# A deformable cross-attention and mixture-of-experts kernel: the bias product of the head moved, and the order tables written anew

## The chip, the cores and the metric

One Trainium2 chip, 8 cores. Each core runs the same program on its own eight of the 64 batch elements and exchanges nothing with the others. The time is the device time in microseconds (us) of the slowest core. A core has five engines, each with its own instruction stream: PE (TensorE, matmuls), DVE (VectorE), ACT (ScalarE), POOL (GpSimd) and SP (SyncE, which here only issues loads and stores). They are ordered against each other by semaphores alone.

## What is computed

Cross attention of 256 query rows (x, normalised) on 120 context rows, 16 heads of 16, where each head reads the context at 5 positions only. The positions come from a product of the queries (the offsets), and keys and values are interpolated linearly there. Behind it stands a router over 8 experts of which each row uses the two best. Both halves add to x. Cut from the reference:

```python
off = jnp.einsum('bqd,ed->bqe', Qp, Woff) + boff        # Qp: queries with their bias
sign_lens = (1 - mask).sum(-1).astype(jnp.float32) - 1.0
loc_x = jnp.mod(ref + off + loc, sign_lens[:, None, None, None])
...
sk = 0.5 * (w0 * _gather_pad0(Kh, i0) + w1 * _gather_pad0(Kh, i1))
sv = 0.5 * (w0 * _gather_pad0(Vh, i0) + w1 * _gather_pad0(Vh, i1))
attn = jax.nn.softmax(jnp.einsum('bhqd,bhqkd->bhqk', Qh / math.sqrt(HD), sk), axis=-1)
ctx = jnp.einsum('bhqk,bhqkd->bhqd', attn, sv)
...
x = x + _L0_xattn_ref(ctx_1024, ctx_1024, _layernorm(x, axis=-1), mask_BxS2_if0, ...)
x = x + _L0_ffn_ref(_layernorm(x, axis=-1), ...)        # top 2 of 8 experts
```

## The kernel before, in words

A core goes through its batch elements 0 to 7, whose stages overlap. For one batch element:

- **Normalise and transpose.** DVE takes statistics of x, POOL the inverse deviation, DVE writes xn (L1160). PE transposes it into the PSUM bank misc[1] (`x_transpose`, L1700), ACT copies it out as xn_t (L970).
- **Positions.** PE multiplies xn_t by wpos (`offsets`, L1723, into misc[1]). DVE adds base and takes the remainder (z, L1180 to L1205), ACT and DVE cut the result into three bf16 parts (below, ix_hi, ix_mid on ACT; rest, ix_lo on DVE).
- **Keys and values.** PE multiplies the context by a matrix of differences into misc[0] (L1712), ACT copies it (dctx_t, L982), PE multiplies by the weights into misc[1] (`keys_values`, L1730), DVE writes dkv (L1222).
- **Queries.** DVE and POOL split xn_t (upper, L1172; xn_lo), PE does 12 matmuls in two halves (L1746), ACT writes q_x in four pieces (L1015).
- **Gathers.** The 5 x 4 pairs of offset and head group are 20 units, done two at a time (a pair). A unit is a clip function of its positions, 128 x 1024, times dkv. For a *ramped* unit SP fetches the positions to all partitions (512 KB, L735, six buffers) and ACT makes the function in two passes (`relu`, L946, and `cap`, L952). For a *direct* unit PE spreads the positions (L1613) and DVE clips (L1140). `gather` (L1632) is 8 matmuls for each unit, into gather_ps[0] or [1]. ACT copies the pair out, or DVE does and multiplies it by q_x.
- **Attention.** PE scores (L1673), DVE and ACT the softmax; PE spreads the probabilities (`weights`, L1654), DVE multiplies the gathered values (prod_v, L1290), POOL adds; PE projects (L1687).
- **Experts.** PE transposes (`moe_transpose`, L1757) into expert_ps[0], ACT copies (mx_t, L1039), PE routes (L1766), then the gate's turn and bias products (L1777, L1783) and the expert products in groups of six (L1809).

The order on every engine is set by two tables of numbers, PLAN (for all batch elements) and DIFFER (by batch element). They give each stage a moment, in quarter steps. `schedule()` sorts them, and each engine runs through the moments and issues what is due, within one moment in a fixed sequence of stages:

```python
for s in MOMENTS:
    for b, n in due("spread", s):
        ...
    for b, m in due("gather", s):
        gather(b, 2 * m)
        gather(b, 2 * m + 1)
```

So one number moved changes the place of a stage on its engine; the semaphores are unchanged by it.

In the head, before this loop, PE does the product of the query and offset weights (L1818, into misc[0]), the bias product (L1823, into misc[1]) and the product that counts the valid rows (L1828, into expert_ps[0]). DVE's `setup_positions` adds boff to the bias product (bpos, L1441), makes base from it (L1443) and then the lengths (lens, L1446 to L1451). boff comes by six small loads that ACT's queue issues (L933). x_transpose of batch 0 writes the bank that bpos reads, and waits for it.

## Time and profile before

| | |
|---|---|
| median of 3 runs | 392.2 us (391.81 to 393.01) |
| profiled execution | 390.03 us |
| its span, slowest core | 388.4 us (cores 384.4 to 388.4) |
| PE busy | 334.9 us, 86% |
| DVE busy | 330.8 us, 85% |
| ACT busy | 280.6 us, 72% |
| POOL busy | 213.6 us, 55% |

The span runs from the first to the last instruction of the slowest core; 1.63 us of the execution lie around it. The profiled execution lies 2.17 us below the median of the runs. Busy shares are averages over the span; from the first microseconds, in which everything waits for loads, to the last 40, in which ACT does little, the engines change places.

### The profile page before, as it was taken

The page shows a single profiled execution, that of the slowest core. Times are in us where ns is not written, and L with a number is a line of the kernel's source. Part 1 is how long each engine was busy: PE and PEld are TensorE (multiplying, and loading weights), DVE is VectorE, ACT ScalarE, POOL GpSimd, SP SyncE. Part 2 cuts the span into 40 slices and gives each one's busy share as a digit, 9 for nine tenths or more (in the row PEclk, how much of TensorE's full clock was granted, in tenths as well). Part 3 has the DMA queues.
Part 4 walks back from the last instruction along what each step waited for, and adds up shares of the span by engine and source line. Part 5 has one row for each costly group of instructions (what it writes and reads, how often), then busy time and mean ns, then how long its engine had stood idle before and what let it go on. Part 6 is the DMA issues. An engine that isn't in the chain of part 4 may idle for free.

```text
span 388.4 us, 10349 instructions; the slowest of 8 cores (384.4 to 388.4 us)
## 1 busy us (share of the span) xinstructions
PE 334.9 (86%) x3006; PEld 216.5 (56%) x3006; DVE 330.8 (85%) x743; ACT 280.6 (72%) x400; POOL 213.6 (55%) x199
## 2 busy tenths in 40 slices
PE   2466788689999999999999998999988999878894
PEld 2343345344556565766666666566654665646773
DVE  3498997999899999989999989879879789988753
ACT  1129999999898979897889798989998681220220
POOL 3020196209717566668176856970576648667435
PEclk9999999999999999999999999999989999998989
DMA  6579689869859985947377938775887500200000
GB/s 168 128 190 279 156 245 328 212 171 258 209 163 212 206 234 159 240 140 241 93 230 198 259 84 246 234 188 182 256 180 213 150 8 15 76 8 28 0 30 27
DMA packets 29518, 64.50 MB, mean 166 GB/s; under 512 B 7078, under 2 KB 16022, under 8 KB 29464
## 3 DMA queue, kind: packets, MB, share of 16 engines
q1 hardware_dynamic: 28650, 63.82, 59.7%
q8 instruction: 26, 0.43, 0.5%
q14 instruction: 28, 0.23, 0.2%
q10 hardware_dynamic: 814, 0.02, 0.1%
HBM read 59.96 MB, written 2.49 MB: 161 GB/s over the span
## 4 chain that ended last, share of the span: by engine, by line
PE 48%; DVE 19%; issue 14%; DMA 7%; ACT 6%; POOL 2%; ACTq 1%; DVEq 1%; SPq 1%; POOLq 0%
PE expert_ps L1809 13%; PE gather_ps L1632 11%; DVE clip_d L1140 4%; PE misc L1673 4%; PE spread_ps L1613 4%; PE misc L1687 3%; PE misc L1654 3%; DVE prod_v L1290 3%; DMA gathered<-in_we 3%; DMA clip_r<-units_ix 3%; PE spread_ps L1809 2%; PE misc L1730 2%; PE misc L1723 2%; ACT q_x L1015 2%; PE misc L1746 2%
## 5 line engine op out<-in xcount | busy, mean ns | idle before, releaser
L946 ACT ACTIVATE clip_r<-clip_r,cons 128x1024 f32<-128x1024 f32 x96 | 108.6, 1150 | 3.7 <-DMA clip_r<-units_ix 3.7
L952 ACT ACTIVATE clip_r<-clip_r 128x1024 f32<-128x1024 f32 x96 | 99.5, 1058 | 1.2
L864 POOL TENSOR_TENSOR sum_v<-sum_v,prod_v 128x512 f32<-128x512 f32 x56 | 73.3, 1318 | 33.0 <-DVE prod_v L1290 32.3
L1140 DVE TENSOR_SCALAR clip_d<-spread_ps 128x1024 f32<-128x1024 f32 x64 | 77.7, 1214 | 5.1 <-PE spread_ps L1613 4.8
L1632 PE MATMUL gather_ps<-clip_r,dkv 128*32 128x256 f32 x768 | 58.4, 389 | 7.2 <-ACT clip_r L952 4.2
L1809 PE MATMUL expert_ps<-we_hi,mx_lo 128*128 128x512 f32 x104 | 46.6, 448 | 1.7 <-DVE logits L1349 0.8
L856 POOL TENSOR_TENSOR gathered<-gathered,q_x 128x512 f32<-128x512 f32 x24 | 32.0, 1337 | 28.3 <-ACT gathered L963 28.3
L1613 PE MATMUL spread_ps<-pos,spread 128*128 128x256 bf16 x256 | 39.0, 274 | 7.6 <-DVE clip_d L1140 7.2
L1290 DVE TENSOR_TENSOR prod_v<-misc,gathered 128x512 f32<-128x512 f32 x56 | 38.3, 684 | 5.9 <-PE misc L1654 5.3
L1809 PE MATMUL expert_ps<-we_lo,mx_hi 128*128 128x512 f32 x104 | 42.2, 406 | 0.0
L1809 PE MATMUL expert_ps<-we_hi,mx_hi 128*128 128x512 f32 x104 | 42.1, 405 | 0.0
L1632 PE MATMUL gather_ps<-clip_d,dkv 128*32 128x256 f32 x512 | 40.2, 379 | 1.0 <-DVE clip_d L1140 0.7
L1423 DVE SCALAR_TENSOR_TENSOR acc<-expert_ps,gate,acc 128x256 f32<-128x256 f32 x68 | 32.5, 481 | 8.6 <-PE expert_ps L1809 3.9
L1236 DVE TENSOR_TENSOR gathered<-gather_ps,q_x 128x512 f32<-128x512 f32 x56 | 38.1, 681 | 1.9 <-PE gather_ps L1632 1.7
L878 POOL TENSOR_TENSOR stream<-stream,part 128x512 f32<-128x512 f32 x16 | 21.0, 1311 | 26.9 <-ACT part L1058 26.1
L1613 PEld LDWEIGHTS spread_ps<-pos,spread 128*128 128x128 bf16 x256 | 21.8, 98 | 24.8 <-issue 22.0
L1632 PEld LDWEIGHTS gather_ps<-clip_r,dkv 128*32 128x32 f32 x768 | 18.7, 108 | 30.0 <-issue 25.4
L1654 PE MATMUL misc<-pr_part,weigh 128*128 128x256 bf16 x140 | 27.3, 277 | 3.7 <-DVE prod_v L1290 2.8
L1809 PEld LDWEIGHTS expert_ps<-we_hi,mx_lo 128*128 128x128 f32 x104 | 20.1, 194 | 10.7 <-issue 7.1
L1632 PEld LDWEIGHTS gather_ps<-clip_d,dkv 128*32 128x32 f32 x512 | 17.4, 110 | 12.0 <-issue 2.2
L1809 PEld LDWEIGHTS expert_ps<-we_hi,mx_hi 128*128 128x128 f32 x104 | 20.2, 195 | 4.8
L1673 PE MATMUL misc<-gathered,cons 128*32 128x160 f32 x512 | 22.3, 312 | 0.2
...
## 6 DMA issues: line engine op xcount, KB each, us to landing
...
```

The source lines that it names most:

```text
L864: nc.gpsimd.tensor_tensor(s, s, prod_v[:, (m - HP) % VB, :], ALU.add).then_inc(sum_v_done[m % HP], 1)
L946: nc.scalar.activation(clip_of(b, u), clip_of(b, u), ACT.Relu, bias=rowc(R_RAMP), scale=-1.0).then_inc(relu_done, 1)
L952: nc.scalar.activation(clip_of(b, u), clip_of(b, u), ACT.Relu, bias=1.0, scale=-1.0).then_inc(cap_done, 1)
L1140: nc.vector.tensor_scalar(clip_of(b, u), spread_ps[:, :], 0.0, 1.0, ALU.max, ALU.min).then_inc(bound_done, 1)
L1236: nc.vector.tensor_tensor(flat(gathered[b.par][:, 2 * m:2 * m + 2, :]), gather_ps[m % 2][:, :], flat(keyed(b, m)), ALU.mult).then_inc(keye ...
L1290: nc.vector.tensor_tensor(into, weights_ps(b, m), flat(gathered[b.par][:, 2 * m:2 * m + 2, :]), ALU.mult).then_inc(prod_v_done, 1)
L1423: nc.vector.scalar_tensor_tensor(acc[:, t, :], product, gate[:, t, e:e + 1], acc[:, t, :], ALU.mult, ALU.add).then_inc(expert_done, 1)
L1613: mm = nc.tensor.matmul(spread_ps[:, j * Q:(j + 1) * Q], spread[:, GH * ROW_UNITS.index(u) + j, :], pos[b.par][:, :], start=True, stop=True)
L1632: mm = nc.tensor.matmul(gather_ps[u // 2 % 2][32 * j:32 * j + 32, u % 2 * Q:(u % 2 + 1) * Q], dkv[b.par][:, 32 * h:32 * h + 32], clip_of(b ...
L1654: mm = nc.tensor.matmul(weights_ps(b, m)[:, u % 2 * Q:(u % 2 + 1) * Q], weigh[:, u % HG, :], pr_part[:, :, u // HG, :], start=True, stop=True)
L1673: mm = nc.tensor.matmul(misc[1][32 * g:32 * g + 32, 0:NK * QR], score_w[:, g % 2, r, :], gathered[b.par][:, :, r * QR:(r + 1) * QR].rearra ...
L1809: mm = nc.tensor.matmul(job_ps(b, j), xs[:, d, t * P:(t + 1) * P], ws[:, d, EJ * c * OUT_D:EJ * (c + 1) * OUT_D], start=(n == 1), stop=(n ...
```

## The change

The bias product goes to gather_ps[1], a bank that the gathers use later. Both small products move into a stage of their own, setup_products, with a moment in the table, behind x_transpose of batch 0, which no longer waits for bpos. `setup_positions` does the four operations on the lengths first. All numbers of PLAN and DIFFER are new, so the order changes on all five engines; the amount of work is the same. Line numbers rise by 2 on DVE, ACT and SP, and by 10 for most of PE's.

```diff
     0: {
-        "setup_keep": -59.5, "setup_positions": -58.75, "setup_positions_out": -60, "setup_queries": -55.25,
...
+        "setup_parts": -44, "setup_keep": -59, "setup_products": -59.75, "setup_positions": -58, "setup_positions_out": -59.75,
...
             def setup_positions():
-                dve.wait_ge(setup_mm, 2)
+                dve.wait_ge(setup_mm, 3)
+                nc.vector.tensor_scalar(lens[:, :, 1], expert_ps[0][:, 0:B], 1.0, None, ALU.subtract).then_inc(setup_v, 1)
+                nc.vector.tensor_scalar(lens[:, :, 2], expert_ps[0][:, 0:B], -1.0, 1.0, ALU.mult, ALU.add).then_inc(setup_v, 1)
+                dve.wait_ge(setup_v, 2)
+                nc.vector.reciprocal(lens[:, :, 0], lens[:, :, 1]).then_inc(setup_v, 1)
+                dve.wait_ge(setup_v, 3)
+                nc.vector.tensor_scalar(lens[:, :, 3], lens[:, :, 0], 0.0, None, ALU.mult).then_inc(setup_v, 1)
                 dve.wait_ge(norm_loaded, 16 * len(norm_loads))
                 dve.wait_ge(pos_w_loaded, 16 * len(pos_w_loads))
                 dve.wait_ge(boff_loaded, 16 * len(RUNS))
-                nc.vector.tensor_tensor(bpos[:, :], misc[1][0:POS, 0:1], boff_sb[:, :], ALU.add).then_inc(setup_v, 1)
-                dve.wait_ge(setup_v, 1)
+                nc.vector.tensor_tensor(bpos[:, :], gather_ps[1][0:POS, 0:1], boff_sb[:, :], ALU.add).then_inc(setup_v, 1)
+                dve.wait_ge(setup_v, 5)
                 nc.vector.tensor_scalar(base[:, :], setup[0:POS, S_LOC:S_LOC + Q], bpos[:, 0:1], None, ALU.add
                                         ).then_inc(setup_v, 1)
-                dve.wait_ge(setup_mm, 3)
...
+            def setup_products():
+                pe.wait_ge(bq_loaded, 16)
+                for c in range(DC):
+                    mm = nc.tensor.matmul(gather_ps[1][0:POS, 0:1], woff_rows[:, c * POS:(c + 1) * POS], bq_sb[:, c:c + 1],
+                                          start=(c == 0), stop=(c == DC - 1))
+                mm.then_inc(setup_mm, 1)
+                pe.wait_ge(keep_done, 1)
+                pe.wait_ge(pads_set, 3)
+                nc.tensor.matmul(expert_ps[0][:, 0:B], ones[:, :], keep[:, :], start=True, stop=True
+                                 ).then_inc(setup_mm, 1)
+
             def x_transpose(b):
                 pe.wait_ge(xn_done, b.n + 1)
                 if b.has(1):
                     pe.wait_ge(q_done, HG * b.n)
-                else:
-                    pe.wait_ge(setup_v, 1)
...
                 for b, _ in due("x_transpose", s):
                     x_transpose(b)
+                for _ in due("setup_products", s):
+                    setup_products()
```

PE at the start of the program before: the first product, the bias product, the product that counts valid rows, the transposes of batch 0, its offsets, its context product, its keys and values.

```order
L1818 MATMUL misc0<-room 128x80 x4
L1823 MATMUL misc1<-bq_sb,room 80x1 x2
L1828 MATMUL expert_ps0<-keep,ones 128x8
L1700 MATMUL misc1<-cons,xn 128x128 x4
L1723 MATMUL misc1<-xn_t,wpos 80x256 x2
L1712 MATMUL misc0<-cons,ctx_sb0 128x128 x2
L1730 MATMUL misc1<-wkv_sb,dctx_t 128x512 x2
```

The same place of PE now.

```order
L1828 MATMUL misc0<-room 128x80 x4
L1710 MATMUL misc1<-cons,xn 128x128 x4
L1696 MATMUL gather_ps1<-bq_sb,room 80x1 x2
L1701 MATMUL expert_ps0<-keep,ones 128x8
L1733 MATMUL misc1<-xn_t,wpos 80x256 x2
L1722 MATMUL misc0<-cons,ctx_sb0 128x128 x2
L1740 MATMUL misc1<-wkv_sb,dctx_t 128x512 x2
```

The transposes stand second, and the two small products between them and the offsets.

ACT at the start before, from the copy of the transposes to the first clip function (`clip_r`); the two ix_parts copies are ix_hi and ix_mid.

```order
L970 COPY xn_t<-misc1 128x512
L992 ACTIVATE below<-z,cons 80x256
L998 CAST ix_parts<-below 80x256
L982 COPY dctx_t<-misc0 128x256
L1003 CAST ix_parts<-rest 80x256
L1079 CAST wq_hi<-room 128x512
L976 CAST xn_hi<-upper 128x512
L1015 ACTIVATE q_x0<-misc1,bq_x_sb,cons 128x256 x2
L982 COPY dctx_t<-misc0 128x256
L1015 ACTIVATE q_x0<-misc1,bq_x_sb,cons 128x256 x2
L1083 CAST we_hi<-prod_v 128x1024
```

Behind these stood the copy xn_t of batch 1 and the first clip function. The same place of ACT now, up to the next we_hi.

```order
L994 ACTIVATE below<-z,cons 80x256
L978 CAST xn_hi<-upper 128x512
L1000 CAST ix_parts<-below 80x256
L1005 CAST ix_parts<-rest 80x256
L1081 CAST wq_hi<-room 128x512
L984 COPY dctx_t<-misc0 128x256
L1017 ACTIVATE q_x0<-misc1,bq_x_sb,cons 128x256 x4
L972 COPY xn_t<-misc1 128x512
L948 ACTIVATE clip_r<-clip_r,cons 128x1024
L954 ACTIVATE clip_r<-clip_r 128x1024
L1085 CAST we_hi<-prod_v 128x1024
```

The first dctx_t copy moved behind ix_mid and wq_hi, the second one and a we_hi behind the first clip function.

PE behind the queries of batch 6, before: the MoE's transposes of batch 3, the transposes of batch 7, the router of batch 3.

```order
L1654 MATMUL misc0<-pr_part,weigh 128x256 x2
L1757 MATMUL expert_ps0<-cons,part 128x128 x4
L1613 MATMUL spread_ps<-pos0,spread 128x256 x4
L1700 MATMUL misc1<-cons,xn 128x128 x4
L1654 MATMUL misc0<-pr_part,weigh 128x256 x2
L1632 MATMUL gather_ps1<-clip_r,dkv1 32x256 x4
L1632 MATMUL gather_ps1<-clip_d,dkv1 32x256 x4
L1613 MATMUL spread_ps<-pos0,spread 128x256 x4
L1766 MATMUL expert_ps0<-wr_sb,mx_t 128x8 x4
```

The same stages on PE now.

```order
L1633 MATMUL gather_ps1<-clip_r,dkv1 32x256 x4
L1633 MATMUL gather_ps1<-clip_d,dkv1 32x256 x4
L1655 MATMUL misc0<-pr_part,weigh 128x256 x2
L1614 MATMUL spread_ps<-pos0,spread 128x256 x4
L1710 MATMUL misc1<-cons,xn 128x128 x4
L1655 MATMUL misc0<-pr_part,weigh 128x256 x2
L1767 MATMUL expert_ps0<-cons,part 128x128 x4
L1614 MATMUL spread_ps<-pos0,spread 128x256 x4
L1776 MATMUL expert_ps0<-wr_sb,mx_t 128x8 x4
```

A pair of gathers moved ahead of the transposes of batch 7, and the MoE's transposes behind them, next but one to the router.

PE among batch 7's gathers, where the weights products of batch 5 stand, before: the end of a group of expert products, a spread, a weights product, the next group.

```order
L1809 MATMUL expert_ps0<-we_hi,mx_lo 128x512
L1809 MATMUL expert_ps0<-we_lo,mx_hi 128x512
L1809 MATMUL expert_ps0<-we_hi,mx_hi 128x512
L1613 MATMUL spread_ps<-pos1,spread 128x256 x4
L1654 MATMUL misc0<-pr_part,weigh 128x256 x2
L1809 MATMUL expert_ps1<-we_hi,mx_lo 128x512
```

The same place of PE now.

```order
L1819 MATMUL expert_ps0<-we_hi,mx_lo 128x512
L1819 MATMUL expert_ps0<-we_lo,mx_hi 128x512
L1819 MATMUL expert_ps0<-we_hi,mx_hi 128x512
L1633 MATMUL gather_ps0<-clip_r,dkv1 32x256 x8
L1614 MATMUL spread_ps<-pos1,spread 128x256 x4
L1655 MATMUL misc0<-pr_part,weigh 128x256 x2
```

A pair of gathers, which stood ahead of the expert products, moved in between them and the weights product.

## Rows read from the trace of the kernel before

**Rows 1.** The page: busy time by engine, and the costliest group of second clip functions.

```profile
PE 334.9 (86%) x3006; PEld 216.5 (56%) x3006; DVE 330.8 (85%) x743; ACT 280.6 (72%) x400; POOL 213.6 (55%) x199
...
L952 ACT ACTIVATE clip_r<-clip_r 128x1024 f32<-128x1024 f32 x96 | 99.5, 1058 | 1.2
```

**Rows 2.** Stretches of 20 us: length, busy time by engine, PE's clock, DMA share, GB/s.

```profile
40.00:60.00 20.00, 15.39 (x178) 8.02 (x176) 18.79 (x26) 20.00 (x26) 11.73 (x6) 1.00 0.79 217
60.00:80.00 20.00, 15.38 (x198) 8.93 (x198) 17.08 (x29) 18.54 (x26) 8.57 (x7) 1.00 0.84 243
```

**Rows 3.** The chain that ended last, first 20 us: start, duration, what.

```profile
5.91 6.01 DMA boff_sb<-in_boff_col
```

**Rows 4.** Timeline of PE, head: start, duration, operation, count, idle before and releaser.

```profile
7.67 1.97 PE L1818 MATMUL misc<-room 128*128 128x80 f32 x8 [7.67 <-POOL room L804]
...
12.31 1.09 PE L1700 MATMUL misc<-cons,xn 128*128 128x128 f32 x4 [1.84 <-DVE bpos L1441]
14.33 1.97 PE L1723 MATMUL misc<-xn_t,wpos 128*80 128x256 f32 x4 [0.93 <-ACT xn_t L970]
16.09 1.06 PE L1712 MATMUL misc<-cons,ctx_sb 120*128 120x128 f32 x4
20.62 3.75 PE L1730 MATMUL misc<-wkv_sb,dctx_t 128*128 128x512 f32 x4 [3.47 <-ACT dctx_t L982]
```

**Rows 5.** Timeline of DVE, head.

```profile
16.40 0.42 DVE L1180 TENSOR_TENSOR z<-misc,base 80x256 f32<-80x256 f32 x1 [1.91 <-PE misc L1723]
...
19.89 0.68 DVE L1489 TENSOR_TENSOR be_rows<-gathered 32x512 fp32r<-32x512 f32 x1
```

**Rows 6.** Timeline of ACT, head.

```profile
19.01 0.60 ACT L992 ACTIVATE below<-z,cons 80x256 f32<-80x256 f32 x1 [4.93 <-DVE z L1205]
...
20.01 0.36 ACT L982 COPY dctx_t<-misc 128x256 f32<-128x256 f32 x1
21.31 0.41 ACT L1003 CAST ix_parts<-rest 80x256 bf16<-80x256 f32 x1 [0.94 <-DVE rest L1210]
21.65 0.62 ACT L1079 CAST wq_hi<-room 128x512 fp32r<-128x512 f32 x1
...
31.44 1.07 ACT L1083 CAST we_hi<-prod_v 128x1024 fp32r<-128x1024 f32 x1
...
33.03 1.15 ACT L946 ACTIVATE clip_r<-clip_r,cons 128x1024 f32<-128x1024 f32 x1
```

**Rows 7.** Timeline of ACT, two waits between 60 and 80 us.

```profile
66.36 1.05 ACT L1083 CAST we_hi<-prod_v 128x1024 fp32r<-128x1024 f32 x1 [0.84 <-DVE prod_v L1498]
...
74.26 0.60 ACT L992 ACTIVATE below<-z,cons 80x256 f32<-80x256 f32 x1 [0.41 <-DVE z L1205]
```

**Rows 8.** Timeline of PE, near 240 and 299 us.

```profile
239.08 0.61 PE L1757 MATMUL expert_ps<-cons,part 128*128 128x128 f32 x4
...
241.36 0.63 PE L1700 MATMUL misc<-cons,xn 128*128 128x128 f32 x4 [1.22 <-ACT q_x L1015]
...
243.58 0.96 PE L1766 MATMUL expert_ps<-wr_sb,mx_t 128*128 128x8 f32 x8
...
299.31 0.38 PE L1654 MATMUL misc<-pr_part,weigh 128*128 128x256 bf16 x2 [1.59 <-DVE prod_v L1290]
```

**Rows 9.** Timeline of ACT, the same stretch near 240 us.

```profile
239.71 0.58 ACT L963 COPY gathered<-gather_ps 128x512 f32<-128x512 f32 x1
240.18 1.04 ACT L1015 ACTIVATE q_x<-misc,bq_x_sb,cons 128x256 f32<-128x256 f32 x2
...
242.13 0.60 ACT L1039 COPY mx_t<-expert_ps 128x512 f32<-128x512 f32 x1
```

**Rows 10.** Timeline of PE, one pair of gathers and the product behind it.

```profile
290.09 0.64 PE L1632 MATMUL gather_ps<-clip_r,dkv 128*32 128x256 f32 x8
290.54 0.61 PE L1632 MATMUL gather_ps<-clip_d,dkv 128*32 128x256 f32 x8
```

**Rows 11.** The fetches of positions (L735) from 20 to 60 us, 15 of them.

```profile
DMA to landing us min/median/max: 4.4/8.0/12.3
```

More of the change, by code:

```diff
@@ new lines @@
+    "position_modulo": -40.5, "position_below": -37, "position_wrap": -36, "position": -44, "position_hi": -43,
+    "position_rest": -33.5, "position_mid": -40.25, "position_low": -41.75, "context": -43.5, "context_out": -45,
+    "keys_values": (-38.25, -37.25), "differences": -32.75, "queries": (-36.25, -36), "queries_out": (-35.75, -31),
+    "spread": (-31, -29.75, -28, -23.5, -19, -11.25, -8.75, -7.75),
+    "bound": (-29.25, -24.5, -21.75, -14.25, -11, -5, -1.25, -0.25),
+    "fetch": (-34, -31.5, -27.25, -25.25, -24, -21.75, -21, -17.75, -17, -13.25, -11.75, -11.5),
@@ new lines @@
+    "moe_transpose": 63.25, "mx_t_out": 68, "mx_split": 66.25, "mx_upper": 72, "mx_lower": 83.5, "router": 64.25,
+    "logits_add": 66.25, "logits_max": 68.75, "logits_less": 70, "moe_exponentials": 72.75, "moe_total": 73,
+    "moe_inverse": 73.5, "moe_weights": 74.25, "best": 74.75, "chosen": 76, "others": 92, "gate": 78.5,
+    "gate_split": 85.5, "gate_turn": 100.25, "gate_out": 95.75, "gate_bias": 104.25, "bias_out": 97.5,
+    "expert": (75.5, 76, 78.75, 81.5, 82, 84.75, 85.75, 93.25),
+    "weigh_job": (81.75, 84, 85.25, 85.75, 87, 90.25, 91.25, 96), "add_parts": (91.75, 98.25), "add_experts": 109,
@@ L187 @@
-        "keys_values": (-55.5, -54.5), "differences": -52, "queries": (-51.75, -51), "queries_out": (-50, -47.75),
-        "spread": (-49, -41.75, -40, -34.5, -30.25, -25.25, -24.5, -23.5, -19.25, -18.75),
-        "bound": (-47, -36, -33.25, -29.75, -25, -24.25, -22.5, -21.75, -20.75, -17.25),
-        "fetch": (-52.25, -47.25, -46.25, -42.25, -41.75, -40.5, -39, -37.5, -33.75, -31),
-        "relu": (-47, -43.25, -38, -35.25, -26.25, -22.75, -22.25, -20.75, -19.75, -15.25),
-        "cap": (-43.25, -38, -32.5, -32, -24, -22, -19.75, -19, -18.5, -13.75),
@@ new lines @@
+        "keys_values": (-53.75, -53.25), "differences": -48.75, "queries": (-52.75, -49.25),
+        "queries_out": (-50, -47.75),
+        "spread": (-44.75, -43, -40.25, -33.75, -32.25, -26.75, -24.5, -21.5, -19.5, -19.25),
+        "bound": (-41.75, -32.75, -32.75, -28.75, -28.75, -24, -21, -20, -18, -15.75),
+        "fetch": (-49, -48.75, -45.25, -43.75, -43.25, -43, -42.75, -39.25, -38.5, -38),
+        "relu": (-44, -43.75, -42.75, -34.25, -28, -25.25, -24.5, -21.5, -18.5, -16.75),
+        "cap": (-44, -39.75, -38.75, -29.75, -27.75, -24.75, -21.5, -19.5, -16.75, -13.5),
```

418 lines of the change are left out of this document (196 added, 222 removed).

## Prediction

> **What bounds the kernel now.** The page gives no single bound: PE is busy for 334.9 us of 388.4 and VectorE for 330.8 [rows 1], so the 53.5 us in which PE stands are what a new order can win. The table by stage tells where they lie. From 40 to 60 us ScalarE works 20.00 of 20 and PE 15.39; from 60 to 80 ScalarE 18.54, VectorE 17.08, PE 15.38 [rows 2]. So the start is the head's chain and then ScalarE's clip functions, and only later PE itself. Then I read the chain that ended last for the first 20 us: the six boff loads, 6.01 us of landing, end at 11.92 [rows 3], and PE's transposes stand behind them for 1.84 us, released by VectorE's bpos addition [rows 4]. Last come the timelines of the engines round each place where PE or ScalarE waits in the present trace, set beside the two orders.
>
> **The change, part by part.** *The head edit.* PE's first product ends at 9.64 (7.67 + 1.97), the bias and lengths products behind it at 10.47 (12.31 less the idle 1.84) [rows 4]. Without the wait the transposes of batch 0 start at 9.65 instead of 12.31, end at 10.75, and the two products follow; they took 0.8 behind the first one (9.64 to 10.47), and now lie beside ScalarE's copy of xn_t. Offsets follow as before about 2.0 behind the transposes' start: 11.7 instead of 14.33, a lead of 2.6, ending at 13.7 [rows 4]. This does not reach z in full. VectorE's bpos still needs boff (11.92); now four small operations on the lengths stand ahead of it, so that base, the two pos and dbias end at about 14.4, and upper of batch 0, about as long as z's own 0.42, has been put ahead of z. z starts at about 14.8 where it started at 16.40 after an idle 1.91 [rows 5]: VectorE leads by 1.6.
>
> *The rest of the head.* The lead has to pass ScalarE. Before, the context copy (dctx_t, 20.01) stood ahead of ix_mid (21.31) and wq_hi (21.65) [rows 6]; now it stands behind both (order of ScalarE below). z ends at 17.2; below, xn_hi and ix_hi on ScalarE to 18.8; the be_rows operations on VectorE, which ended at 20.57 (19.89 + 0.68), now end at 18.9; rest 19.1 to 19.5; ix_mid 19.6; wq_hi to 20.6; the copy to 20.9; so keys and values start at 21.15 where they started at 20.62 [rows 4 to 6], 0.5 later. The keys and values take 3.75 [rows 4], to 24.9; dkv follows and the queries start at about 25.9, but a context product (1.06 in the head) now stands between their halves. So the first clip function starts at about 33.2, against 33.03 [rows 6], with a context copy (0.36) and a we_hi (1.07) not yet done that were done before. That is 0.2 + 0.36 + 1.07 = 1.6 us of lateness on the engine that is full up to 60. VectorE, by contrast, is ahead, and the first pair of gathers is set directly behind the first two clip functions.
>
> What takes the 1.6 up: before the first exponentials ScalarE waited 0.84 for prod_v, a piece of expert weights, and later 0.41 for z [rows 7]. In the new order a clip function stands ahead of the exponentials in place of that we_hi, and z(1) leads by 0.3, so I let both waits go: 1.25. The remaining 0.4 lies inside the 1.46 that ScalarE idled from 60 to 80 [rows 2]. **Head: 0**, with bounds of -1.6 (VectorE's lead kept) and +1.6 (ScalarE's lateness kept).
>
> A rule of the Trainium skill speaks against the new place of the copy: "TensorE: Matmul & The Clock Gate", section "Architectural detail: the array is 16× 32×32, not 1× 128×128", says that ScalarE and VectorE take their instructions strictly in order. The trace agrees: the context product ended at 17.15 (16.09 + 1.06), the copy began at 20.01, behind ix_hi [rows 4, 6]. By the rule the head comes out as above; if the copy could pass the waiting instructions, keys and values would start at about 18.9 and the sum would be up to 2 us lower.
>
> *The queries of batch 6, near 240.* PE's x_transpose(7) waited 1.22 for ScalarE's q_x [rows 8]. Counted from the two orders, ScalarE has one second clip function less (1.06) and one gathered copy more (0.58) ahead of the first of these q_x, and no copy between them: 0.5 earlier at the start, and the four in one row end at 240.3 instead of 241.22 (240.18 + 1.04) [rows 1, 8, 9]. PE has a pair of gathers more (1.0) and the MoE's transposes less (0.6) ahead: it arrives at about 240.6. The wait goes: **-1.2** (0 if ScalarE is 1 us later; nothing beyond the wait).
>
> *The router of batch 3, straight behind.* Cover between the MoE's transposes and its router shrinks from 2.8 us (a spread, 0.6 up to the idle 1.22, and then 241.36 to 243.58) to one spread, some 0.5. ScalarE does a second and a first clip function (1.06 + 1.15) behind q_x, then mx_t: 240.3 + 2.2 + 0.6 = 243.1, and 0.14 to PE. PE has done x_transpose, weights, transposes and spread by 242.3. New wait: **+0.9** (0.3 if ScalarE stands idle at mx_t; 2.7 if mx_t lags its product by the 2.45 us that it did, 242.13 against 239.69) [rows 1, 8, 9].
>
> *The weights product at 299.* PE waited 1.59 for VectorE's prod_v, behind six expert products and a spread [rows 8]. Now a pair of gathers stands between them; such a pair takes 1.0 (290.09 to 291.15 [rows 10]), and its clip functions were long there at 293.5, when it ran before. It fills the wait: **-1.0** (0, if VectorE's order makes prod_v later by as much; at most -1.59).
>
> *Everything else* are permutations of rows, which I price at nothing: ScalarE's wait at its bias copy of batch 3 goes too, but no wait of PE ends on ScalarE there; the loads and fetches stand up to 1.2 later at the head, covered by ScalarE's work up to 33; the tail's order is nearly the same. Two pairs of neighbouring spreads move from batch 1 to batch 0, where ScalarE, not PE, is full. I give these together bounds of ±1.5, about one wait such as the 1.59 [rows 8].
>
> Sum: 0 - 1.2 + 0.9 - 1.0 = -1.3. The profiled execution took 390.03 us (span 388.4 and 1.63 around it), 2.17 below the median of the runs, so the change would take it to 388.7; the runs' median goes from 392.2 to **390.9**.
>
> **The rivals.** *Head kept whole.* VectorE's lead of 1.6 reaches the end as well: 390.9 - 1.6 = 389.3. For it: ScalarE idled 4.93 ahead of below [rows 6], so it can follow. Against it: keys and values start later, and ScalarE's stage is full.
> *Nothing measurable.* A measurement of this kernel can tell about 0.3% (1.2 us) from no change. If ScalarE's 1.6 lateness is not absorbed: 390.9 + 1.6 = 392.5. For it: PE's waits from 40 to 80 hang on clip functions, and the wait of 0.84 ends on a piece that VectorE makes; that piece may come later too.
> *Slower.* One mechanism: the first clip function has to wait for its fetch. All six fetches now stand behind the first pos load and two other large loads, the first some 1.2 later, at 22.7; fetches of that stretch took 4.4 to 12.3 us, median 8.0 [rows 11]. At 8.0 it is there at 30.7, in time for 33.2; at 12.3 it comes at 35.0, 1.8 late. ScalarE is then late by 1.6 + 1.8 = 3.4, and with its full stage behind: 390.9 + 3.4 = 394.3. It decides against the kernel from 2.5 us of lateness, a first clip function past 34.1. Against it: five of the six fetches leave earlier than before.
>
> **How the numbers follow.** Chances: the sum 0.32, head kept 0.11, nothing measurable 0.28, slower 0.29. So faster by over 0.3% is 0.43, within 0.3% 0.28, slower 0.29. The low end is the head kept with the other permutations at their best (389.3 - 1.5 = 387.8); the high end the slower case with two thirds of the router's bound added (394.3 + 1.2 = 395.5). About 2 in 10 is left out by that: orders placed anew in some hundred places. The sum's own range is 389.4 to 392.4.
>
> **What would show it.** In the changed profile: transposes of batch 0 at 9.7 and z near 14.8; keys and values at 21.1, released by ScalarE's context copy; the first clip function at 33.2, and not released by a DMA; ScalarE full up to 60 and its exponentials of batch 0 at 67 to 68; no wait of PE at x_transpose(7); one near 0.9 at the router of batch 3; the weights product of batch 5 without its 1.59. The forecast is wrong if ScalarE waits for a fetch near 33, if the first exponentials come past 69, or if new waits of PE over 1 us stand between 80 and 300, where I priced the permutations at nothing.

## The result, and the profile after

Over 18 runs each the kernel went from a median of 392.66 us (391.2 to 397.63) to 396.34 us (393.56 to 428.39); the ratio is **1.0091, 95% interval 1.0066 to 1.0116**. Three of the changed kernel's executions, 401.2 to 428.39 us, were slow ones, and all ratios here and below are of fast executions alone. The changed kernel is slower by 0.9%; 390.9 was forecast, and 396.34 lies outside the range (on the forecast's base of 392.2 the ratio gives 395.8, 0.3 above the high end). The profiled execution took 396.18 us with a span of 394.6 on its slowest core. The page of the changed kernel, busy time by engine and the clock in 40 slices:

```profile
PE 341.5 (87%) x3006; PEld 219.4 (56%) x3006; DVE 330.1 (84%) x743; ACT 282.3 (72%) x400; POOL 213.8 (54%) x199
...
PEclk9996998999999999999999999999989998997969
```

On this core, core 1, PE is busy 6.6 us longer than in [rows 1], which are of core 0, with the same 3006 products at a mean granted clock of 0.961 against 0.986. In the mean of the eight cores the span grew by 3.0 us (386.8 to 389.8), PE's busy time by 1.3 (334.2 to 335.5), ScalarE's by 1.6 and VectorE's by 0.5: most of the time went into waits. The three timelines that follow are of core 1 in the changed kernel: start, duration, engine, line, out<-in, the tile, the count, and in brackets the idle time ahead and what ended it. First PE in the head and behind it:

```profile
9.04 1.06 PE L1710 MATMUL misc<-cons,xn 128*128 128x128 f32 x4
...
11.03 1.97 PE L1733 MATMUL misc<-xn_t,wpos 128*80 128x256 f32 x4
...
20.74 3.75 PE L1740 MATMUL misc<-wkv_sb,dctx_t 128*128 128x512 f32 x4 [6.89 <-ACT dctx_t L984]
25.75 0.55 PE L1756 MATMUL misc<-xn_hi,wq_lo 128*128 128x256 f32 x1 [1.26 <-POOL xn_lo L841]
...
31.75 0.63 PE L1710 MATMUL misc<-cons,xn 128*128 128x128 f32 x4 [1.83 <-ACT q_x L1017]
33.31 1.96 PE L1733 MATMUL misc<-xn_t,wpos 128*80 128x256 f32 x4 [0.93 <-ACT xn_t L972]
35.72 1.08 PE L1633 MATMUL gather_ps<-clip_r,dkv 128*32 128x256 f32 x8 [0.44 <-ACT clip_r L954]
...
41.52 0.60 PE L1614 MATMUL spread_ps<-pos,spread 128*128 128x256 bf16 x4 [1.21 <-DVE clip_d L1142]
```

The head stands where it was forecast: transposes of batch 0 at 9.04, offsets at 11.03 (13.18 before on this core), keys and values at 20.74 behind the context copy. In the mean of the eight cores the offsets lead by 2.6 us (11.29 against 13.93). That lead is gone at x_transpose(1): 31.75 here, 31.3 in the mean, against 31.0 before. ScalarE, the same stretch:

```profile
19.60 0.62 ACT L1081 CAST wq_hi<-room 128x512 fp32r<-128x512 f32 x1
20.12 0.37 ACT L984 COPY dctx_t<-misc 128x256 f32<-128x256 f32 x1
...
32.59 0.59 ACT L972 COPY xn_t<-misc 128x512 f32<-128x512 f32 x1 [0.97 <-PE misc L1710]
33.07 1.15 ACT L948 ACTIVATE clip_r<-clip_r,cons 128x1024 f32<-128x1024 f32 x1
...
39.39 0.62 ACT L978 CAST xn_hi<-upper 128x512 fp32r<-128x512 f32 x1 [0.74 <-DVE upper L1174]
...
44.41 0.59 ACT L965 COPY gathered<-gather_ps 128x512 f32<-128x512 f32 x1 [0.68 <-PE gather_ps L1633]
```

The first clip function starts at 33.07 and no DMA releases it. VectorE:

```profile
14.24 0.41 DVE L1182 TENSOR_TENSOR z<-misc,base 80x256 f32<-80x256 f32 x1
...
35.45 0.42 DVE L1182 TENSOR_TENSOR z<-misc,base 80x256 f32<-80x256 f32 x1 [3.59 <-PE misc L1733]
...
40.16 1.21 DVE L1142 TENSOR_SCALAR clip_d<-spread_ps 128x1024 f32<-128x1024 f32 x1
42.29 1.23 DVE L1142 TENSOR_SCALAR clip_d<-spread_ps 128x1024 f32<-128x1024 f32 x1 [0.92 <-PE spread_ps L1614]
```

VectorE stands 3.59 us ahead of z of batch 1, and its second clip comes at 40.16; PE's spread waits for that clip (41.52 above), and VectorE's third clip for the spread. In the kernel before, the same core had upper and a spread ahead of z, and the second clip ahead of the end of z's chain:

```profile
34.73 0.42 DVE L1180 TENSOR_TENSOR z<-misc,base 80x256 f32<-80x256 f32 x1 [0.37 <-PE misc L1723]
...
37.46 1.21 DVE L1140 TENSOR_SCALAR clip_d<-spread_ps 128x1024 f32<-128x1024 f32 x1
```

In the mean of the eight cores VectorE's wait ahead of z of batch 1 is 2.63 us now and was 0.15. This is the stretch where the kernel falls behind. x_transpose(2), which stands behind all ten spreads of batch 0 in both orders, starts at 57.3 before and 59.8 after (mean of eight cores); the last MoE transposes at 364.31 and 367.65. So 2.5 of the 3.3 us are lost by 60.

The late second clip alone is not the loss. Counted from x_transpose(1), in the mean of the cores, the second clip comes at 6.4 us before and 8.3 now, the fifth at 14.7 and 15.3, the sixth at 16.8 and 19.1, the tenth at 26.4 and 28.6. So the lag shrinks to 0.6 by the fifth clip and is back at the sixth. Between these two VectorE now does work that stood ahead of the fifth clip before (core 1, changed kernel):

```profile
47.17 1.23 DVE L1142 TENSOR_SCALAR clip_d<-spread_ps 128x1024 f32<-128x1024 f32 x1 [0.92 <-PE spread_ps L1614]
48.31 0.47 DVE L1212 SCALAR_TENSOR_TENSOR rest<-ix_parts,cons,below 80x256 f32<-80x256 bf16 x1
49.16 0.69 DVE L1224 TENSOR_TENSOR dkv<-misc,dbias 128x512 f32<-128x512 f32 x1 [0.37 <-PE misc L1740]
...
50.97 1.22 DVE L1142 TENSOR_SCALAR clip_d<-spread_ps 128x1024 f32<-128x1024 f32 x1
```

PE near 240 and 300, core 1 of the changed kernel, answering [rows 8]:

```profile
245.65 0.60 PE L1710 MATMUL misc<-cons,xn 128*128 128x128 f32 x4
...
248.14 0.98 PE L1776 MATMUL expert_ps<-wr_sb,mx_t 128*128 128x8 f32 x8
...
300.09 0.38 PE L1655 MATMUL misc<-pr_part,weigh 128*128 128x256 bf16 x2 [0.39 <-DVE prod_v L1292]
...
304.72 0.47 PE L1819 MATMUL expert_ps<-we_hi,mx_lo 128*128 128x512 f32 x1 [1.64 <-DVE acc L1425]
```

x_transpose(7) and the router of batch 3 do not wait, on any core; the weights product waits 0.39 in place of 1.59, but 4.6 us on an expert product now waits 1.64 for VectorE's accumulation. That new wait stands on all eight cores, 1.64 to 1.66.

### The profile page after: what moved, and what is told of

Read it like the earlier page. It is cut to its first block, busy times and chain, and to the rows that moved or that the text cites. A ratio compares the mean times of both kernels' runs of the same rounds, so it can differ in the third digit from the quotient of the medians.

```text
span 394.6 us, 10347 instructions; the slowest of 8 cores (383.6 to 394.6 us)
## 1 busy us (share of the span) xinstructions
PE 341.5 (87%) x3006; PEld 219.4 (56%) x3006; DVE 330.1 (84%) x743; ACT 282.3 (72%) x400; POOL 213.8 (54%) x199
## 4 chain that ended last, share of the span: by engine, by line
PE 59%; DVE 15%; issue 12%; ACT 6%; DMA 3%; POOL 2%; ACTq 1%; DVEq 1%; POOLq 0%; SPq 0%
PE expert_ps L1819 17%; PE gather_ps L1633 13%; PE misc L1674 5%; PE spread_ps L1614 5%; PE misc L1655 3%; PE misc L1688 3%; PE spread_ps L1819 3%; DVE clip_d L1142 3%; DVE prod_v L1292 2%; PE misc L1740 2%; PE misc L1756 2%; ACT clip_r L954 2%; PE misc L1733 2%; DMA boff_sb<-in_boff_col 2%; ACT clip_r L948 2%
## 5 line engine op out<-in xcount | busy, mean ns | idle before, releaser
L1819 PE MATMUL expert_ps<-we_hi,mx_lo 128*128 128x512 f32 x104 | 47.4, 456 | 3.7 <-DVE acc L1425 2.6
L858 POOL TENSOR_TENSOR gathered<-gathered,q_x 128x512 f32<-128x512 f32 x24 | 31.2, 1302 | 35.5 <-ACT gathered L965 35.4
L1614 PE MATMUL spread_ps<-pos,spread 128*128 128x256 bf16 x256 | 39.9, 280 | 8.1 <-DVE clip_d L1142 8.0
L880 POOL TENSOR_TENSOR stream<-stream,part 128x512 f32<-128x512 f32 x16 | 20.6, 1286 | 29.5 <-ACT part L1060 28.9
L1633 PEld LDWEIGHTS gather_ps<-clip_r,dkv 128*32 128x32 f32 x768 | 19.3, 110 | 25.7 <-issue 20.5
L1674 PE MATMUL misc<-gathered,cons 128*32 128x160 f32 x512 | 24.0, 323 | 1.3 <-issue 1.3
L1740 PE MATMUL misc<-wkv_sb,dctx_t 128*128 128x512 f32 x32 | 18.4, 680 | 7.2 <-ACT dctx_t L984 7.2
L1017 ACT ACTIVATE q_x<-misc,bq_x_sb,cons 128x256 f32<-128x256 f32 x32 | 15.9, 561 | 11.0 <-PE misc L1756 10.9
```

The lines of the kernel that those rows point to most:

```text
L1614: mm = nc.tensor.matmul(spread_ps[:, j * Q:(j + 1) * Q], spread[:, GH * ROW_UNITS.index(u) + j, :], pos[b.par][:, :], start=True, stop=True)
L1633: mm = nc.tensor.matmul(gather_ps[u // 2 % 2][32 * j:32 * j + 32, u % 2 * Q:(u % 2 + 1) * Q], dkv[b.par][:, 32 * h:32 * h + 32], clip_of(b ...
L1674: mm = nc.tensor.matmul(misc[1][32 * g:32 * g + 32, 0:NK * QR], score_w[:, g % 2, r, :], gathered[b.par][:, :, r * QR:(r + 1) * QR].rearra ...
L1819: mm = nc.tensor.matmul(job_ps(b, j), xs[:, d, t * P:(t + 1) * P], ws[:, d, EJ * c * OUT_D:EJ * (c + 1) * OUT_D], start=(n == 1), stop=(n ...
```

## The experiments

Each kernel was run beside the kernel before on the same chip, and the ratio is to that. The table gives what each row of the argument uses: starts of PE's x_transpose(1) and (2), VectorE's busy time from 31 to 46 us and the granted clock from 30 to 40, all means over the eight cores of the profiled execution, and the ratio.

| kernel | x_t(1) | x_t(2) | VectorE 31–46 | clock 30–40 | ratio, 95% interval |
|---|---|---|---|---|---|
| before | 31.0 | 57.3 | 13.3 | 0.94 | 1 |
| changed | 31.3 | 59.8 | 9.9 | 0.75 | 1.0091 [1.0066, 1.0116] |
| head_only | 29.1 | 55.5 | 13.7 | 0.96 | 0.9964 [0.9937, 0.9991] |
| tables_only | 33.1 | 62.0 | 10.2 | 0.73 | 1.0167 [1.0132, 1.0202] |
| old_then_new (at 62) | 29.5 | 55.9 | 13.5 | 1.00 | 1.0007 [0.9972, 1.0042] |
| new_then_old (at 62) | 30.7 | 59.5 | 9.8 | 0.74 | 1.0121 [1.0086, 1.0156] |
| old31_then_new | 29.4 | 59.6 | 10.1 | 0.81 | 1.0088 [1.0058, 1.0118] |
| new31_then_old | 31.2 | 57.1 | 12.6 | 0.94 | 0.9987 [0.9960, 1.0015] |
| after_fill_late | 31.3 | 59.5 | 10.0 | 0.92 | 1.0139 [1.0082, 1.0195] |
| after_fill_both | 31.4 | 59.8 | 9.7 | 0.92 | 1.0053 [1.0018, 1.0088] |
| before_fill_both | 31.5 | 57.7 | 13.4 | 0.95 | 1.0043 [1.0014, 1.0071] |
| after_copy_early | 31.6 | 60.3 | 9.3 | 0.78 | 1.0110 [1.0079, 1.0140] |
| after_copy_lower | 31.1 | 59.9 | 9.9 | 0.79 | 1.0068 [1.0042, 1.0094] |
| after_z_behind | 30.9 | 62.9 | 12.0 | 0.72 | 1.0183 [1.0156, 1.0209] |
| after_alternate | 31.5 | 59.9 | 9.9 | 0.69 | 1.0080 [1.0045, 1.0115] |
| after_alt_fill | 30.9 | 59.2 | 10.4 | 0.81 | 1.0071 [1.0042, 1.0099] |
| pe_old | 30.6 | 71.3 | 5.8 | 0.59 | 1.0399 [1.0363, 1.0435] |
| act_old | 31.5 | 70.7 | 6.3 | 0.63 | 1.0375 [1.0339, 1.0411] |
| pe_act_old | 30.9 | 69.5 | 6.8 | 0.87 | 1.0345 [1.0298, 1.0391] |
| pe_dve_old | 30.7 | 72.2 | 8.3 | 0.58 | 1.0597 [1.0544, 1.0649] |

**Is it the clock?** PE's granted clock falls from 2.4 to 1.2 GHz round 30 to 40 us on all eight cores of the changed kernel, on three before. Idle products, whose results nothing reads, fill the waits ahead of it.

```diff
 (PE, x_transpose of batch 1; after_fill_late, after_fill_both, before_fill_both)
+    fill(1, 512)
 (PE, context product of batch 0; five in after_fill_both, two in before_fill_both)
+    fill(5, 512)
 (PE, offsets of batch 1; all three)
+    fill(1, 256)
```

> The changed kernel with two idle products put on PE in the stretch in which it waits for ScalarE's q_x and xn_t (ahead of the transposes and ahead of the offsets of batch 1); their results are read by nobody. Theory 1 (clock): in the changed kernel all eight cores fall to half of TensorE's clock between 30 and 40 us, where in the profile of before three did; the offsets of batch 1, the first gathers and keys and values take about twice as long there, which costs about 2 us that ScalarE's full stage hands on. Filled, the clock stays up there and the kernel gains 1 to 3 us on the changed one (ratio to before 1.001 to 1.006). Theory 2 (order): the loss comes from where the tables put ScalarE's and VectorE's work, and the time stays within 1 us of the changed kernel (ratio 1.007 to 1.012).

> As after_fill_late, and five more idle products of 512 columns on PE behind the first context product, where PE stands 6.9 us until keys and values. Theory 1 (clock): keys and values and the queries run at the full clock too (3.75 falls to about 2.0), so the first clip function starts up to 2 us sooner and the dip at 30 to 40 us is gone: ratio to before 0.996 to 1.004. If the idle products themselves run at half of the clock they end later than 20.7 and delay keys and values by up to 2 us. Theory 2 (order): PE's clock there does not set the time; ratio 1.007 to 1.014.

> The kernel before with idle products at the same places (two of 512 columns behind the first context product, one of 512 and one of 256 ahead of the transposes and offsets of batch 1). Theory 1 (clock): 3 of 8 cores show a fall there, so a gain of 0 to 1.5 us, ratio 0.996 to 1.000. Theory 2: ratio 0.999 to 1.004, from the idle products' own time.

The clock of 30 to 40 rose from 0.75 to 0.92 in both filled versions of the changed kernel, and x_transpose(2) stayed at 59.5 and 59.8. Core by core it is the same: their cores that kept 1.00 from 30 to 40 take 27.7 to 29.0 us from x_transpose(1) to x_transpose(2), the cores of the kernel before that kept it 25.9 to 26.8. So the clock is not what makes that stretch late. For the whole time this is less clear. The ratios differ from the changed kernel's in opposite directions (1.0139, wide, and 1.0053, whose interval overlaps 1.0091); why the first is slower, though its last MoE transposes stand at 366.8, sooner than the changed kernel's 367.65, stays open. The second, 1.0053, lies between the two ranges expected for it, and before_fill_both, at 1.0043, just above both of its own; the two lie within each other's intervals, although x_transpose(2) is 2.1 us apart in them. So with PE filled in both orders no difference of the whole time is shown, and what part the clock, or the cost of the filling, has in it stays open.

**The head edit, the order, and where in the order.** In these the order is a table of moments; a splice takes the events up to a point from one table and the rest from the other, on all five engines' queues.

```diff
 (head_only: the head code of the change, all moments of the kernel before)
+    "setup_products": -58.75,
 (tables_only: the moments of the change, the head code of the kernel before)
-    setup_products behind the first transposes, lengths ahead of the biases
 (old_then_new, new_then_old: the orders are joined at PE's scores of batch 0)
 (old31_then_new, new31_then_old: at PE's x_transpose(1), ScalarE's copy of xn_t(1),
  VectorE's statistics of batch 2)
```

> The kernel before with the hand edit alone: bias product in the gathers' bank and behind the first transposes, lengths ahead of the bias addition; all old tables, setup_products due with the transposes of batch 0. The context copy stays ahead of ix_mid and wq_hi. Theory 1 (clock): z leads by about 2 us, keys and values start 1.5 to 2 us sooner; whether the clock falls near 30 decides: without a fall on most cores ratio 0.995 to 0.998, with a fall on all eight 1.000 to 1.004. Theory 2 (the new tables are what costs): ratio 0.994 to 0.998.

> The new tables with the old head code (bias product ahead of the transposes, which wait for the bias addition). If hand edit and tables add up (0.9964 and 1.0091 for both): ratio 1.010 to 1.015. If the new tables hide the late offsets, since the copy stands behind ix_mid and wq_hi anyway: 1.007 to 1.010.

> The hand edit, the old order on every engine up to the scores of batch 0 (about 62 us: PE up to the first score, VectorE up to the softmax's maximum, ScalarE up to its exponentials), and from there the new order. Known: the hand edit with the old order alone gave 0.9964. Theory A (the new order loses in the first 60 us, and is as good as the old one behind): ratio 0.990 to 0.999. Theory B (the new order loses behind 62 us): 1.004 to 1.012.

> The other half: the hand edit, the new order up to the scores of batch 0 and from there the old order. Theory A: ratio 1.004 to 1.012, with the transposes of batch 1 at about 31 us on PE and those of batch 2 at about 60. Theory B: 0.994 to 1.000.

> The changed head code with the order of the kernel before up to about 31 us (x_transpose of batch 1, ScalarE's copy of xn_t of batch 1, VectorE's statistics of batch 2), and the new order behind it. Theory A (the order of the first 31 us costs the time): ratio 0.995 to 1.002, x_transpose(1) near 29. Theory B (the order from 31 to 62 costs it): ratio 1.007 to 1.012 in spite of an x_transpose(1) near 29.

> The counterpart: the new order up to about 31 us and the order of the kernel before behind it, where VectorE has upper and one spread ahead of z of batch 1. Theory A (the order of the first 31 us costs the time): x_transpose(1) near 31, ratio 1.007 to 1.012. Theory B (the order from 31 to 62): x_transpose(1) near 31, but ratio 1.003 or less.

The edit alone makes the kernel faster, 0.9964, and the new tables alone slower, 1.0167, above both ranges expected. The four splices place the loss. Old order to 62 us and new behind: 1.0007, between the two ranges expected. New to 31 and old behind: 0.9987. Old to 31 and new behind: 1.0088, as slow as the whole change, although x_transpose(1) comes 1.9 us sooner in it. Two pairs differ in the order from 31 to 62 alone: old31_then_new and old_then_new (1.0088 and 1.0007), new_then_old and new31_then_old (1.0121 and 0.9987). Two differ in the order behind 62 alone, and go opposite ways with intervals that overlap: old_then_new and head_only (1.0007 and 0.9964), the changed kernel and new_then_old (1.0091 and 1.0121). **The loss is in the order between 31 and 62 us.** From x_transpose(1) to x_transpose(2) it takes 25.9 to 26.5 us in the five kernels with the old order there, and 28.2 to 30.2 in nearly all with the new one. The mark on the engines is VectorE's work from 31 to 46: 12.6 to 13.7 us in the five kernels with the old order there, 9.3 to 10.4 in nearly all with the new one (the two kinds of exception are told below). Three stretches of core 1, new31_then_old first, then the changed kernel, then old31_then_new (stretch, length, busy PE, PEld, VectorE, ScalarE, GpSimd, PE's clock, DMA share, GB/s):

```profile
31.00:36.00 5.00, 3.10 (x15) 1.52 (x13) 4.00 (x10) 4.91 (x7) 0.51 (x1) 1.00 0.83 302
36.00:41.00 5.00, 4.15 (x46) 1.95 (x50) 4.47 (x7) 4.94 (x7) 0.00 (x0) 1.00 0.75 239
41.00:46.00 5.00, 2.96 (x39) 1.51 (x39) 5.00 (x8) 5.00 (x7) 0.47 (x1) 1.00 0.68 164
```

```profile
31.00:36.00 5.00, 2.87 (x12) 1.50 (x16) 1.41 (x3) 3.93 (x6) 0.28 (x1) 0.67 0.58 234
36.00:41.00 5.00, 4.03 (x22) 1.39 (x14) 4.82 (x11) 4.26 (x7) 1.55 (x2) 0.65 0.47 92
41.00:46.00 5.00, 3.21 (x40) 1.50 (x40) 3.17 (x4) 4.32 (x7) 4.02 (x3) 1.00 0.95 263
```

```profile
31.00:36.00 5.00, 2.94 (x25) 1.13 (x23) 4.42 (x12) 3.87 (x5) 0.00 (x0) 1.00 0.98 339
36.00:41.00 5.00, 3.30 (x36) 1.68 (x36) 3.47 (x4) 3.92 (x6) 0.00 (x0) 0.77 1.01 227
41.00:46.00 5.00, 3.45 (x34) 1.51 (x27) 2.56 (x3) 4.33 (x5) 3.63 (x4) 0.89 0.73 279
```

With the old order behind 31, ScalarE works 14.85 of 15 us and VectorE 13.47. With the new one ScalarE works 12.51 and 12.12, VectorE 9.40 and 10.45. In old31_then_new it is so at a clock of 1.00, 0.77 and 0.89. Again PE's clock does not decide: that run's core 0, at 1.00 from 30 to 40, takes the longest of the eight from x_transpose(1) to x_transpose(2), 31.7 us, and the four cores at 0.66 take 29.9. In new31_then_old VectorE's second and third clip, and PE's spread between them, stand thus (core 1):

```profile
36.08 1.21 DVE L1164 TENSOR_SCALAR clip_d<-spread_ps 128x1024 f32<-128x1024 f32 x1
...
38.22 1.23 DVE L1164 TENSOR_SCALAR clip_d<-spread_ps 128x1024 f32<-128x1024 f32 x1 [0.53 <-PE spread_ps L1636]
```

```profile
37.44 0.60 PE L1636 MATMUL spread_ps<-pos,spread 128*128 128x256 bf16 x4 [0.28 <-DVE clip_d L1164]
```

The second clip is at 36.08 where the changed kernel has it at 40.16, with x_transpose(1) 1.3 us apart (30.43 and 31.75).

**Which place in the head.** The context copy moved back ahead of ix_mid and wq_hi, and then GpSimd's xn_lo too (moments renumbered in quarters).

```diff
 (ScalarE, both)
-    "context_out": -58.0
+    "context_out": -58.5
 (GpSimd, after_copy_lower: ahead of the norm of batch 1)
-    "xn_lower": -59.25
+    "xn_lower": -59.5
```

> The changed kernel with one number changed: the context copy of batch 0 stands on ScalarE ahead of ix_mid and wq_hi again. Theory A with the copy as the cause: keys and values start at about 18.3 instead of 20.9, the transposes of batch 1 at about 29, and most of the 2.5 us reaches the end: ratio 1.000 to 1.005. If the loss up to 60 us is ScalarE's later order (clip functions ahead of we_hi and of the context copy of batch 1), half or more of the lead is gone by the transposes of batch 2 and the ratio is 1.005 to 1.010.

> The changed kernel with two moves: ScalarE's context copy of batch 0 stands behind ix_hi, ahead of ix_mid and wq_hi, and GpSimd's xn_lo of batch 0 stands ahead of the norm of batch 1 (as before the change). Both theories: keys and values at about 18.8, queries at about 23.6 in place of 25.8, x_transpose(1) near 29.5 in place of 31.4, first clip function near 31. Theory A (what the new order loses is the lateness of the first 31 us, at the copy and at xn_lo): the lead of 2 us reaches the end, ratio 0.998 to 1.003. Theory B (the loss arises behind x_transpose(1), in VectorE's order, where z of batch 1 now stands ahead of spreads that it could make while it waits, 3.59 us on core 1): VectorE still waits there, only earlier, and the ratio stays at 1.006 or more.

PE and GpSimd of after_copy_early, then PE of after_copy_lower, core 1:

```profile
18.76 3.75 PE L1761 MATMUL misc<-wkv_sb,dctx_t 128*128 128x512 f32 x4 [4.88 <-ACT dctx_t L1005]
25.74 0.55 PE L1777 MATMUL misc<-xn_hi,wq_lo 128*128 128x256 f32 x1 [3.23 <-POOL xn_lo L862]
```

```profile
23.21 0.95 POOL L839 TENSOR_TENSOR rstd<-var_eps,pows 128x2 f32<-128x2 f32 x1
24.13 1.26 POOL L862 TENSOR_TENSOR xn_lo<-xn_t,upper 128x512 fp32r<-128x512 f32 x1
```

```profile
25.85 0.55 PE L1777 MATMUL misc<-xn_hi,wq_lo 128*128 128x256 f32 x1 [1.94 <-DVE dkv L1245]
```

Three waits lie on top of each other at the queries: with the copy early they wait for xn_lo, which stands behind the norm of batch 1 on GpSimd; with that moved too, for VectorE's dkv, behind the statistics of batch 1 and two spreads. Each time they start at 25.7 to 25.9, and x_transpose(1) stays past 31, where 29.5 was expected of after_copy_lower. The ratios are 1.0110, above both ranges expected, and 1.0068. The copy alone is not the cause; as the lead never reached x_transpose(1), these two runs say nothing of what such a lead would be worth.

**Which place behind 31.** VectorE's idle time ahead of z(1) filled:

```diff
 (VectorE: two spreads and upper(1) ahead of z(1))
-    "xn_split": -71.0   "position_start": -72.75   "setup_spread": (..., -52.25, -51.75, ...)
+    "xn_split": -72.0   "position_start": -71.75   "setup_spread": (..., -52.5, -52.25, ...)
```

> The changed kernel with one move on VectorE: two spreads of batch 0 and upper of batch 1 (0.68, 0.68 and 0.42 us) stand ahead of z of batch 1 instead of behind it. Both theories: the idle stretch ahead of z(1), 3.59 us on core 1, falls to about 1.5 and VectorE has some 1.8 us more work done at 36 us. Theory B (VectorE's order costs the time): ratio 1.004 or less, and ScalarE and PE wait less between 38 and 45. Theory A (what comes before x_transpose(1) costs it): the same waits stand on PE and ScalarE before 33, ratio 1.007 to 1.011.

It became slower by twice as much, 1.0183, above both ranges expected. VectorE and GpSimd of it, core 1:

```profile
36.12 1.52 DVE L1207 TENSOR_SCALAR turns_i<-z,lens 80x256 int32<-80x256 f32 x1
37.88 2.24 DVE L1215 SCALAR_TENSOR_TENSOR rest<-turns_i,lens,z 80x256 f32<-80x256 int32 x1 [0.24 <-DVE turns_i L1207]
```

```profile
36.33 1.17 POOL L832 MEMSET pr_part<- 128x1280 bf16 x1
37.45 2.40 POOL L918 TENSOR_TENSOR we_lo<-gathered,prod_v 128x1024 fp32r<-128x1024 f32 x1
```

An earlier upper(1) set GpSimd's xn_lo (which ends 0.27 into the first of the two), memset and we_lo free beside the chain of z. The two short operations took 1.52 and 2.24 us where in the changed kernel, with GpSimd idle there, they take 0.34 and 0.48: 2.9 us on this core, and x_transpose(2) is 3.1 later in the mean (62.9). All eight cores show it (1.51 to 2.30 and 2.24 to 2.25), and on each the first ends about 0.15 us behind the memset and the second 0.28 behind we_lo. The busy time of 12.0 in the table holds these. The Trainium skill's page "SBUF — State Buffer", section "SBUF: two separate sides", says that VectorE in some of its operations and GpSimd lock a port pair against each other for a whole instruction; the trace agrees, with the two ends 0.15 and 0.28 us behind GpSimd's.

Then one engine's order of 31 to 62 alone, or two, taken from the kernel before:

```diff
 (pe_old, act_old, pe_act_old, pe_dve_old: the named engines, 31 to 62 us)
-    order of the changed kernel
+    order of the kernel before
```

> The changed kernel in which only PE takes the order of the kernel before between x_transpose(1) and the scores of batch 0 (about 31 to 62 us): context product of batch 2 and one spread ahead of and behind offsets(1), and gathers alternating with spreads where the changed order has two pairs of gathers in a row. Theory C (PE's order and its lower granted clock there cost the time: PE 0.69 to 0.80 from 30 to 40, VectorE's clips waiting for spreads 0.94, 1.50 and 0.92): the clock stays above 0.9, the clips' waits for spreads fall below 0.6 each, ratio 1.004 or less. Theory D (ScalarE's order costs it: it has nothing to do ahead of xn_t(1), and its gathered copy stands ahead of clip functions and waits 2.0): ratio 1.006 to 1.011.

> The changed kernel in which only ScalarE takes the order of the kernel before in that stretch: the context copy of batch 1 and the first we_hi (0.35 + 1.07 us) ahead of xn_t(1), xn_hi(1) earlier, the first gathered copy behind a further clip function. Theory D: its waits of 1.24, 0.74 and 2.00 us (core 1) go, ratio 1.004 or less. Theory C: PE's order and clock are unchanged and the clip functions then wait for spreads instead; ratio 1.006 to 1.011.

> Both together, VectorE, GpSimd and the loads as in the changed kernel. Theories C and D: 1.004 or less, and if both have a part, lower than either alone. If it stays at 1.006 or more, what costs the time is VectorE's or GpSimd's order in the stretch (upper, one z operation and the first prod_v behind; the memset and we_lo of GpSimd ahead).

> PE and VectorE in the order of the kernel before in that stretch, ScalarE as in the changed kernel: VectorE makes upper(1) and spreads ahead of z(1) and has its second clip earlier. If VectorE's order adds to PE's: ratio 0.003 or more below that of the kernel with PE's order alone. If ScalarE's waits are what counts: 1.006 or more.

All four are 13 us or more slower than the kernel before, 1.0345 to 1.0597, where no theory expected more than 1.011 of the first two. PE of pe_old and ScalarE of act_old, core 1:

```profile
37.23 1.19 PE L1743 MATMUL misc<-cons,ctx_sb 120*128 120x128 f32 x4 [6.41 <-ACT dctx_t L1005]
```

```profile
40.40 0.62 ACT L999 CAST xn_hi<-upper 128x512 fp32r<-128x512 f32 x1 [5.50 <-DVE upper L1195]
```

One engine's old order waits for what another's new order has put late, so these runs don't tell which engine's order costs the time. They show what a loss there is worth: in pe_old and act_old x_transpose(2) is 11.5 and 10.9 us later than in the changed kernel, the last MoE transposes 10.0 and 11.5 later. Most of what is given up by 60 is still missing at the end.

Last, small moves that keep the engines in step:

```diff
 (after_alternate; PE: the fourth spread between two pairs of gathers; ScalarE: gathered copy one cap later)
-    "spread": (..., -55.25, ...)   "gather": (..., -55.5, ...)    "gather_out": (-54.0, ...)
+    "spread": (..., -55.5, ...)    "gather": (..., -55.25, ...)   "gather_out": (-53.75, ...)
 (after_alt_fill, with that: context copy of batch 1 and first we_hi ahead of xn_t(1),
  context product of batch 2 ahead of offsets(1))
```

> The changed kernel with two moves: PE's fourth spread of batch 0 stands between the second and third pair of gathers instead of behind both (as in the order of the kernel before, where pairs and spreads alternate), and ScalarE's first gathered copy stands behind one more of its second clip functions. If the pairs in a row are what costs the time (VectorE's clips wait for spreads, ScalarE for the gather): VectorE's wait for that spread (0.68 to 1.5 by core) and ScalarE's for the gather go, x_transpose(2) comes 1 to 2 us earlier than 59.8, ratio 1.003 to 1.006. If the waits and the lower clock before 36 us are what costs it: x_transpose(2) at 59.5 or later, ratio 1.007 to 1.011.

> The same two moves, and the waits round x_transpose(1) filled as in the order of the kernel before: ScalarE's context copy of batch 1 and its first we_hi (0.35 and 1.07 us) stand ahead of its copy of xn_t(1), and PE's context product of batch 2 between x_transpose(1) and offsets(1). If the waits and the lower clock before 36 us cost the time: ScalarE's wait ahead of xn_t(1), 0.98 to 1.24, goes, the granted clock of 30 to 40 rises above 0.85, x_transpose(2) comes at 57.5 to 58.5, ratio 0.999 to 1.004. If only the pairs in a row count: no better than without these moves.

Alternation alone leaves x_transpose(2) at 59.9, so the two pairs of gathers in a row are not by themselves the cause; with the waits filled as well it is 59.2, where 57.5 to 58.5 was expected if these waits were. Both ratios overlap the changed kernel's. In after_alt_fill, core 1, the wait for the second clip still stands:

```profile
39.33 0.60 PE L1635 MATMUL spread_ps<-pos,spread 128*128 128x256 bf16 x4 [2.39 <-DVE clip_d L1163]
```

There VectorE has the whole chain of z of batch 1, upper(1) and a gathered product ahead of that clip. Which moves between 31 and 62 hold the loss stays open: VectorE's old order was not run against the others' new one (that each would wait for the other is argued from the orders, not shown).

**The best kernel** is head_only: the edit of the head with the order left as it was, 389.95 us, 0.9964 of the kernel before [0.9937, 0.9991]. Its queries start at 24.07 and its x_transpose(1) at 29.1 in the mean (25.86 and 31.0 before).

## Why the prediction was wrong

*The head edit*: as forecast. Transposes at 9.04 (9.65 forecast), offsets at 11.03 (11.7), z at 14.24 (14.8); the forecast read core 0, these are of core 1, and the mean of the eight is 9.24, 11.29 and 14.59. By itself the edit is worth 0.4%.

*The rest of the head*: the times were met. Keys and values at 20.74 (21.15), behind ScalarE's copy, which started at 20.12 behind wq_hi at 19.60 although its product had ended at 13.85 (12.79 + 1.06); queries at 25.75 (25.9), but released by xn_lo, which the forecast had not seen; first clip function at 33.07 (33.2). The lateness at 33 that was worked out from this was there: in the mean the first clip function starts at 32.59 (32.53 before), with the context copy and a we_hi (0.36 and 1.07) not yet done.

*"Head: 0"*: this is the step that failed, with the step next to it, *"everything else are permutations of rows, which I price at nothing"*. I let 1.25 of ScalarE's lateness be taken up by two waits that were to go, and gave the order from 31 to 62 no price. From 60 to 80 ScalarE is indeed busy 19.4 to 19.5 us of 20 on seven cores, 18.5 before in the mean. But new waits came ahead of that: from 40 to 60 it works 18.7 to 19.1 us on the eight cores, where it was full, 20.00, on every one before, and from 31 to 46 it loses 0.9 us against the kernel before in the mean (13.94 less 13.00), VectorE 3.4 (13.3 less 9.9); against new31_then_old, on core 1, 2.3 (14.85 less 12.51) and 4.1 (13.47 less 9.40). z of batch 1, which was to lead by 0.3, came 0.2 later in the mean (34.83 against 34.66). The exponentials of batch 0 came at 69.4 in the mean of the cores, 67.6 to 72.7, where 67 to 68 was forecast and past 69 named as the sign of a miss. The splices put the price of the order from 31 to 62 at 0.8% (1.0007 against 1.0088) to 1.3% (0.9987 against 1.0121), about 3 to 5 us, where 0 stood, with ±1.6 for the head and ±1.5 for the permutations. Which of the moves there hold it stays open. The sentence that "two pairs of neighbouring spreads move" and "VectorE, by contrast, is ahead" passed over it: VectorE had done 1.6 us more work by 20 us than before the change (mean of the cores), and no more by 35, behind its wait for z(1). A new wait of PE of 1.0 us, for GpSimd's sum, also stands near 110 on all eight cores.

*x_transpose(7), -1.2*: the wait went, but the size was read from one core. Before, that wait for q_x is over 0.95 us on three cores only (1.22, 1.87, 1.37), a mean of 0.60 over eight.

*Router of batch 3, +0.9*: no such wait on core 1, nor on any other, so a miss on the cautious side; on core 1 a spread ahead of it waits 0.54 for a clip.

*Weights product, -1.0*: 1.59 became 0.39, and 1.64 came back at the expert product behind. Not a gain.

*The rival that came to the right side*, slower at 394.3, had another mechanism: the first clip function waiting for its fetch. It did not happen; that the time lay on that side was luck for this rival. The range missed since its high end took that mechanism and not the order behind it.
